# Scores in two blocks over four banks, with the output projection between them, in the attention of a token tower with routed experts

## The chip, the cores and the metric

One Trainium2 chip, one core. The metric is the device time in microseconds (us) of one execution, from the runs of the kernel on the chip; lower is better.

## The reference

8 x 256 tokens of width 192 go through three steps: a token embedding (three convolutions over one-hot classes, then a layer norm), an attention over the batch with positive features, and a mixture of 8 experts (top 2) beside a shared network. Everything is float32. The attention, to which the change belongs:

```python
q = elu(x @ Wq) + 1          # x: layer norm of the embedding, 4 heads of 64
k = elu(x @ Wk) + 1
v = x @ Wv
num[t] = q[t] . sum(s <= t) k[s] v[s]      # over each sequence of 256 tokens, per head
den[t] = max(q[t] . sum(s <= t) k[s], 1e-6)
h = h + ((num / den) @ Wo) * sigmoid(x @ Wg)
```

Then `h = h + alpha * shared(x3) + (1 - alpha) * routed(x3)`, x3 being the layer norm of the new h.

## The kernel before

The 2048 tokens are 16 tiles of 128, in 4 groups of 4 tiles (a group is two sequences). The kernel writes out the order of each engine's instructions by hand, and all waits between engines are semaphores. Each engine runs its own function `attention(g, before, more)` once for each group: group 0, a loop over groups 1 and 2, and group 3 by itself. While group g is attended to, the next group's embedding is made and normalised, and the results of the group before are finished.

TensorE in a group: `keys_queries` in two halves (float32 split in high and low parts, five products each), `embed` for the next group, `turns` (transposes of the weighted values of the group before), `values_gates`, `output` (output projection of the group before, into banks 6 and 7), and then the heads. `scores(g, n)` gives heads n and n + 1 in banks 4 and 5, with the keys in the partitions. `weighted(g, n)` multiplies them with the values, which carry a column of ones, so that numerator and denominator come out together. Between them come the `transposes` of the next group's normalised rows, and in group 3 `transposes3`, the transposes of the expert stage's input. Product banks, `product_bank(n)`, are banks 6, 7, 2 and 3.

ScalarE evicts: `feature_parts` makes x + 1 in `xp1` and exp(x) in `ex`, of which VectorE's `features` takes max(min(exp(x), 1), x + 1). `heads` copies scores to one of four buffers `sT`. `high_chunk` rounds a third of the next expert weights to their high part, from `stage` to `wgu`; `high` and `high3` evict transposes.

GpSimd: `affine` masks the diagonal blocks of one `sT`; `rsqrt(k, g)` raises a variance to the power -0.5, k = 0 for the embedding, 1 for the attention's norm, 2 for the expert stage's; `low_chunk` subtracts the high part of a weight chunk from `stage`. Chunks of a group are subtracted at the start of the next one, three in a row. When they are, SyncE loads the next into `stage`.

VectorE makes the one-hot rows, features, statistics, norms, the division by the denominator (`divide(g, b)`, b the sequence), `gated` (gate times output projection), `residual` (`h<-gt,h`), and the low parts `low` and `low3` of transposed rows. `divide(g, 0)` frees banks 6 and 7 for the next group's first keys and queries, `divide(g, 1)` banks 2 and 3 for the second.

After the groups come the router, the choice of experts, a scatter of the rows by GpSimd (32 indirect DMAs), and 13 rounds of experts. The shared network fills TensorE during the scatter.

## Time and profile before

| | us |
|---|---|
| median of 3 runs | 339.22 (337.56 to 341.49) |
| profiled execution, device time | 338.29 |
| its span, first to last instruction | 336.3 |
| TensorE busy | 285.9 (85%) |
| VectorE busy | 195.2 (58%) |
| ScalarE busy | 144.2 (43%) |
| GpSimd busy | 134.8 (40%) |

The busy shares are averages over stages that have different limits; what counts for this change is read in the stretch of the groups, 21 to 136 us. Engines: PE is TensorE (PEld its weight loads), DVE VectorE, ACT ScalarE, POOL GpSimd, SP SyncE. In a timeline, "x4" merges four instructions, and the bracket gives the idle time before and what ended it. PEclk is the clock granted to TensorE: 1.00 is 2.4 GHz, 0.50 is 1.2 GHz.

### The profile page before, as it was taken

How to read it: one execution, taken by the hardware profiler on the slowest of the kernel's cores; microseconds unless marked ns; L12 is line 12 of the kernel's file. 1: busy time of each engine (PE TensorE's matmuls, PEld its weight loads, DVE VectorE, ACT ScalarE, POOL GpSimd, SP SyncE). 2: the span in 40 equal slices, each digit the busy share in tenths (PEclk: the TensorE clock that was granted, in tenths of full speed). 3: DMA queues.
4: the chain of work that ended last, by engine and by line, in shares of the span. 5: the costliest groups of instructions: out<-in, count | busy, mean ns of one | idle time of the engine just before them, and what ended most of it. 6: DMA issues, size and time to landing. Idle time of an engine off the chain costs nothing.

```text
span 336.3 us, 5732 instructions
## 1 busy us (share of the span) xinstructions
PE 285.9 (85%) x1702; PEld 254.4 (76%) x1703; DVE 195.2 (58%) x535; ACT 144.2 (43%) x331; POOL 134.8 (40%) x149
## 2 busy tenths in 40 slices
PE   1759799879898856999789999768998999999990
PEld 1747679768787746686668898668998999998890
DVE  3845785888689574174974523125555655662395
ACT  3228646737546720614611202113665665653250
POOL 0411651546238550010427777600345345455152
PEclk9979999997999985899979999959999999999997
DMA  6999050005004102300102222232224224211593
GB/s 192 252 202 222 5 161 7 1 1 140 0 2 99 41 2 79 132 0 3 27 21 73 79 74 83 71 85 56 69 75 131 82 82 123 79 58 60 173 317 99
DMA packets 25163, 29.06 MB, mean 86 GB/s; under 512 B 3175, under 2 KB 21178, under 8 KB 25142
## 3 DMA queue, kind: packets, MB, share of 16 engines
q1 hardware_dynamic: 21624, 21.72, 24.6%
q0 software_dynamic: 3408, 7.00, 6.0%
q8 instruction: 12, 0.20, 0.3%
q10 hardware_dynamic: 110, 0.08, 0.1%
q14 instruction: 9, 0.07, 0.1%
HBM read 16.36 MB, written 12.42 MB: 86 GB/s over the span
## 4 chain that ended last, share of the span: by engine, by line
PE 60%; DVE 15%; issue 8%; POOL 6%; DMA 5%; ACT 3%; SPq 1%; DVEq 0%; POOLq 0%; ACTq 0%
PE bank L1336 11%; PE bank L1203 8%; PE bank L1354 6%; PE bank L1147 5%; PE bank L1140 5%; POOL sorted_x L464 4%; PE bank L1103 3%; PE bank L1157 3%; PE bank L1221 3%; PE bank L1115 3%; DMA wgu<-routed 2%; DVE h L1057 2%; DVE stat L690 2%; PE bank L1176 2%; PE bank L1113 1%
## 5 line engine op out<-in xcount | busy, mean ns | idle before, releaser
L473 POOL DMA_INDIRECT routed<-ys,dest x39 | 38.0, 974 | 57.9 <-ACT ys L648 27.3
L1203 PE MATMUL bank<-x3t,wgu 128*128 128x512 f32 x240 | 59.9, 406 | 0.0
L1203 PEld LDWEIGHTS bank<-x3t,wgu 128*128 128x128 f32 x240 | 45.7, 193 | 10.4
L398 POOL TENSOR_TENSOR rstd<-var_eps,half_neg 128x4 f32<-128x4 f32 (+1 forms) x12 | 13.2, 1096 | 75.4 <-DVE var_eps L695 75.4
L602 ACT ACTIVATE sg<-bank 128x512 f32<-128x512 f32 x24 | 14.3, 598 | 61.2 <-PE bank L1203 61.2
L464 POOL DMA_INDIRECT sorted_x<-x,pos x32 | 31.5, 983 | 15.8 <-issue 15.5
L791 DVE TENSOR_TENSOR hid<-bank,sg 128x512 f32<-128x512 f32 x24 | 16.6, 690 | 35.1 <-ACT sg L602 31.6
L1221 PE MATMUL bank<-wsdn,hid 128*128 128x192 f32 x192 | 34.2, 337 | 0.0
L1221 PEld LDWEIGHTS bank<-wsdn,hid 128*128 128x128 f32 x192 | 33.2, 198 | 0.6
L1140 PE MATMUL bank<-xt,wqk 128*128 128x512 f32 x80 | 23.0, 442 | 4.9 <-DVE weighed L746 4.5
L1021 DVE TENSOR_TENSOR hs<-bank,sgs 128x192 f32<-128x192 f32 x39 | 14.0, 358 | 21.3 <-ACT sgs L641 20.7
L411 POOL TENSOR_TENSOR wgu<-stage,wgu 128x768 f32 (+1 forms) x12 | 23.5, 1978 | 3.3 <-ACT wgu L560 3.3
L1354 PEld LDWEIGHTS bank<-wdn,hsT 128*128 128x128 f32 x195 | 24.2, 190 | 0.3 <-issue 0.3
L1354 PE MATMUL bank<-wdn,hsT 128*128 x195 | 24.4, 277 | 0.0
L1140 PEld LDWEIGHTS bank<-xt,wqk 128*128 128x128 f32 x80 | 16.1, 210 | 10.4 <-DVE weighed L746 5.6
L1336 PE MATMUL bank<-wgu,xst_odd 128*128 x90 | 18.8, 349 | 3.4 <-issue 3.4
L1336 PE MATMUL bank<-wgu,xst_even 128*128 x105 | 21.6, 348 | 0.0
L1115 PE MATMUL bank<-vp,sT 128*128 128x65 f32 x128 | 21.3, 293 | 0.0
L404 POOL TENSOR_SCALAR_AFFINE_SELECT sT<-sT 128x256 f32<-128x256 f32 x32 | 14.3, 467 | 16.3 <-ACT sT L540 16.2
L540 ACT ACTIVATE sT<-bank 128x384 f32<-128x384 f32 x32 | 13.9, 488 | 15.4 <-PE bank L1103 15.4
L641 ACT ACTIVATE sgs<-bank 128x192 f32<-128x192 f32 x39 | 12.9, 332 | 16.4 <-PE bank L1336 16.1
L517 ACT ACTIVATE xp<-bank 128x512 f32<-128x512 f32 x16 | 9.6, 599 | 21.9 <-PE bank L1140 18.6
(156 smaller groups left out, 560.6 us busy)
## 6 DMA issues: line engine op xcount, KB each, us to landing
stage<-w_gu_dram SPq DMA_DIRECT2D x12, 384.0 KB, 3.3
sorted_x<-zero SPq DMA_DIRECT2D x1, 3763.5 KB, 24.2
xs<-sorted_x SPq DMA_DIRECT2D x39, 96.5 KB, 2.2
wgu<-routed SPq DMA_DIRECT2D x8, 384.0 KB, 7.0
stage<-w_dn_dram SPq DMA_DIRECT2D x4, 384.0 KB, 4.7
out_dram<-h SPq DMA_DIRECT2D x16, 96.0 KB, 2.1
ids<-windows_dram SPq DMA_DIRECT2D x4, 198.0 KB
routed<-ys,dest POOLq DMA_INDIRECT x39
```

Source lines behind the costliest of these rows:

```text
L404: pool.affine_select(out=diag, in_=diag, compare_op=ALU.is_ge, fill=0.0, base=0, pattern=[[0, 2], [1, P]], channel_multiplier=-1).then_inc ...
L411: pool.tensor_tensor(wgu[:, 1::2, at], stage[:, j, :, :], wgu[:, 0::2, at].bitcast(F32), ALU.subtract).then_inc(s_glo, 1)
L464: pool.indirect_dma_start(out=sorted_x, out_offset=bass.IndirectOffsetOnAxis(ap=pos[:, k, t:t + 1].bitcast(U32), axis=0), in_=x3[:, t, :], ...
L473: pool.indirect_dma_start(out=routed, out_offset=bass.IndirectOffsetOnAxis(ap=dest[:, odd, j:j + 1].bitcast(U32), axis=0), in_=ys[:, odd, ...
L791: dve.tensor_tensor(hid[:, m, :], bank[3 + 2 * (m % 2)][:, :], sg[:, m % 2, :], ALU.mult).then_inc(s_hid, 1)
L1115: mm = pe.matmul(product_bank(2 * b + 1)[:, at], sT[:, n % 4, P + kt * P:2 * P + kt * P], vp[:, 2 * b + kt, hd, :], start=kt == 0, stop=kt ...
L1140: mm = pe.matmul(product_bank(m)[:, :], w, x, start=k == 0, stop=k == 4)
L1147: mm = pe.matmul(product_bank(t)[:, 0:448], x, w, start=k == 0, stop=k == 4)
L1203: mm = pe.matmul(bank[2 + 2 * (m % 2) + k][:, :], w, x, start=n == 0, stop=n == 4)
L1221: mm = pe.matmul(shared_at(g, t), hid[:, m, t * P:(t + 1) * P], wsdn[:, m, :], start=m == 0, stop=m == HTILES - 1)
L1336: mm = pe.matmul(bank[2 + j][:, 0:CHUNK], x, w, start=n == 0, stop=n == 4)
L1354: mm = pe.matmul(down_bank(j, not more), x, w, start=n == 0, stop=n == 4)
```

## The change

- Scores go to four banks, 0, 1, 4 and 5, and to eight buffers `sT`, one for each head. The first two pairs are computed before the output projection, the other two behind it; then four heads are weighted, the transposes done, and the other four weighted. In group 3 `transposes3(1)` stands behind the last head.
- The output projection writes to banks 2 and 3 in every group, not 6 and 7.
- ScalarE's exponentials are written over their input in its bank; the buffer `ex` goes. `features` reads the bank, and `values_gates` waits for the features of a bank and not for its exponential.
- ScalarE makes the three high chunks of a group together, behind the fourth eviction.
- GpSimd: `rsqrt(2, ...)` of a group before is moved from behind the masks to behind the low chunks of a later group; masks 0 to 3 lie before `rsqrt(1)`, 4 to 7 behind it. In group 3 one low chunk lies between the masks, two behind `rsqrt(2, 2)`.
- VectorE: the one-hot rows are made one group earlier, behind the statistics of the embedding; the statistics of the expert stage come behind the features of a later group; `gated` is in one piece behind the statistics of the norm; `divide(g, 0)` comes before `low(g + 1)`.
- The loops over groups of GpSimd and VectorE are written out.

```diff
         xp1 = sa("xp1", [P, 2, GN])
-        ex = sa("ex", [P, 2, GN])
         vp = sa("vp", [P, GT, HEADS, HD + 1])
-        sT = sa("sT", [P, 4, 384])
+        sT = sa("sT", [P, 8, 384])
...
+        def score_bank(n):
...
+            return bank[(0, 1, 4, 5)[n % 4]]
...
             def affine(g, n):
...
                 wait_apart(pool, s_ev, 8 * g + n + 1)
-                diag = sT[:, n % 4, :].rearrange("p (b q) -> p b q", q=P)[:, 0::2, :]
+                diag = sT[:, n, :].rearrange("p (b q) -> p b q", q=P)[:, 0::2, :]
                 pool.affine_select(out=diag, in_=diag, compare_op=ALU.is_ge, fill=0.0, base=0,
...
                         low_chunk(g - 1, j)
+                if g >= 2:
+                    rsqrt(2, g - 2)
                 if more:
                     rsqrt(0, g + 1)
+                for n in range(4):
+                    affine(g, n)
+                if more:
+                    rsqrt(1, g + 1)
+                else:
+                    low_chunk(g, 0)
+                for n in range(4, 8):
+                    affine(g, n)
                 if not more:
-                    low_chunk(g, 0)
-                for n in range(8):
-                    affine(g, n)
-                    if n == 3 and not more:
-                        low_chunk(g, 1)
-                    if n == 3 and more:
-                        rsqrt(1, g + 1)
-                    if n == 4 and not more:
-                        rsqrt(2, g - 1)
-                if before and more:
                     rsqrt(2, g - 1)
+                    low_chunk(g, 1)
+                    low_chunk(g, 2)
...
             rsqrt(1, 0)
-            attention(0, False, True)
-            with pool.Fori(1, GROUPS - 1) as g:
-                attention(g, True, True)
-            attention(GROUPS - 1, True, False)
-            low_chunk(GROUPS - 1, 2)
+            for g in range(GROUPS):
+                attention(g, g > 0, g < GROUPS - 1)
             rsqrt(2, GROUPS - 1)
...
                     act.activation(xp1[:, m % 2, :], product_bank(m)[:, :], ACT.Copy, bias=1.0).then_inc(s_act, 1)
-                    act.activation(ex[:, m % 2, :], product_bank(m)[:, :], ACT.Exp).then_inc(s_act, 1)
+                    act.activation(product_bank(m)[:, :], product_bank(m)[:, :], ACT.Exp).then_inc(s_act, 1)
...
-            def heads(g, more):
+            def heads(g, before, more):
+                if before:
+                    act.wait_ge(s_pv, 8 * g)
                 for n in range(8):
                     act.wait_ge(s_sc, 8 * g + n + 1)
-                    if n >= 4:
-                        act.wait_ge(s_pv, 8 * g + n - 3)
-                    act.activation(sT[:, n % 4, :], bank[4 + n % 2][:, 0:384], ACT.Copy).then_inc(s_ev, 1)
-                    if n == 7 and more:
-                        high(g + 1)
-                    if n == 3 and not more:
-                        high3(0)
-                    if n in (1, 3, 5) and more or n == 1:
-                        high_chunk(g, n // 2 if more else 2)
-                    if n == 7 and not more:
-                        high3(1)
-                if not more:
+                    act.activation(sT[:, n, :], score_bank(n)[:, 0:384], ACT.Copy).then_inc(s_ev, 1)
+                    if n == 3:
+                        for j in range(LANES):
+                            high_chunk(g, j)
+                if more:
+                    high(g + 1)
+                else:
+                    high3(0)
+                    high3(1)
                     high3(2)
...
             def turned(g):
...
                 values_gates(g)
-                if not more:
-                    high_chunk(g, 0)
-                    high_chunk(g, 1)
-                heads(g, more)
+                heads(g, before, more)
...
             def features(g, pair):
...
                     dve.wait_ge(s_act, 8 * g + 2 * m + 2)
-                    dve.scalar_tensor_tensor(out=(kphi, qphi)[m % 2][:, pair, :], in0=ex[:, m % 2, :], scalar=1.0,
+                    dve.scalar_tensor_tensor(out=(kphi, qphi)[m % 2][:, pair, :], in0=product_bank(m)[:, :], scalar=1.0,
                                              in1=xp1[:, m % 2, :], op0=ALU.min, op1=ALU.max).then_inc(s_phi, 1)
...
-            def gated(g, tiles=range(GT), last=False):
+            def gated(g, tiles=range(GT)):
                 for t in tiles:
                     dve.wait_ge(s_wo, 2 * g + t // 2 + 1)
-                    b = bank[(2 if last else 6) + t // 2]
+                    b = bank[2 + t // 2]
...
+            def next_onehot(g):
+                dve.wait_ge(s_win, 16 * g)
+                make_onehot(g)
...
+            def statistics3(g):
+                wait_apart(dve, s_res, GT * (g + 1))
+                statistics(2, g, lambda t: tile_of(h, g, t)[:, 0, :], 1e-5)
...
             def attention(g, before, more):
-                if more:
-                    dve.wait_ge(s_win, 16 * g + 16)
-                    make_onehot(g + 1)
                 if before:
...
                 features(g, 1)
+                if g >= 2:
+                    statistics3(g - 2)
                 if more:
...
                     statistics(0, g + 1, lambda t: emb[:, t, :], 1e-12)
-                if not more:
+                    if g + 2 < GROUPS:
+                        next_onehot(g + 2)
+                    scaled_by_gamma(g + 1)
+                    embedding_norm(g + 1)
+                    statistics(1, g + 1, lambda t: tile_of(h, g + 1, t)[:, 0, :], 1e-5)
+                else:
                     normed3(0)
...
                 if before:
-                    gated(g - 1, (0, 1))
+                    gated(g - 1)
                 if more:
-                    scaled_by_gamma(g + 1)
-                if before:
-                    gated(g - 1, (2, 3))
-                if more:
-                    embedding_norm(g + 1)
-                    statistics(1, g + 1, lambda t: tile_of(h, g + 1, t)[:, 0, :], 1e-5)
                     normed(g + 1)
...
                     residual(g - 1)
+                if not more:
+                    statistics3(g - 1)
+                divide(g, 0)
                 if more:
                     low(g + 1)
-                divide(g, 0)
-                if before:
-                    wait_apart(dve, s_res, GT * g)
-                    statistics(2, g - 1, lambda t: tile_of(h, g - 1, t)[:, 0, :], 1e-5)
...
             dve.wait_ge(s_const, 4)
-            attention(0, False, True)
-            with dve.Fori(1, GROUPS - 1) as g:
-                attention(g, True, True)
+            next_onehot(1)
+            for g in range(GROUPS - 1):
+                attention(g, g > 0, True)
             dve.wait_ge(s_cst, 48)
...
             logits(0)
-            gated(GROUPS - 1, last=True)
+            gated(GROUPS - 1)
             residual(GROUPS - 1)
...
-            def scores(g, n):
+            def scores(g, n, more):
...
                 b, pair = n // 4, n // 2 % 2
-                if n >= 2:
-                    pe.wait_ge(s_ev, 8 * g + n)
                 if n == 0:
                     pe.wait_ge(s_phi, 4 * g + 4)
+                    if more:
+                        pe.wait_ge(s_emb, GT * (g + 2))
+                elif n == 2:
+                    wait(pe, s_oT, 2 * g)
+                else:
+                    pe.wait_ge(s_ev, 8 * g + n - 2)
                 for kt in range(2):
...
                         r = slice(odd * HD, odd * HD + HD)
-                        mm = pe.matmul(bank[4 + odd][:, kt * S:kt * S + S - kt * P], kphi[r, pair, o:o + P],
+                        mm = pe.matmul(score_bank(n + odd)[:, kt * S:kt * S + S - kt * P], kphi[r, pair, o:o + P],
                                        qphi[r, pair, o:b * S + S], start=True, stop=True)
...
                 pe.wait_ge(s_mask, 8 * g + n + 1)
-                pe.matmul(product_bank(2 * b)[:, at], sT[:, n % 4, 0:P], vp[:, 2 * b, hd, :], start=True, stop=True)
+                if n == 0:
+                    pe.wait_ge(s_vg, 8 * g + 8)
+                if n == 4:
+                    wait(pe, s_wog, GT * g)
+                pe.matmul(product_bank(2 * b)[:, at], sT[:, n, 0:P], vp[:, 2 * b, hd, :], start=True, stop=True)
                 for kt in range(2):
-                    mm = pe.matmul(product_bank(2 * b + 1)[:, at], sT[:, n % 4, P + kt * P:2 * P + kt * P],
+                    mm = pe.matmul(product_bank(2 * b + 1)[:, at], sT[:, n, P + kt * P:2 * P + kt * P],
                                    vp[:, 2 * b + kt, hd, :], start=kt == 0, stop=kt == 1)
...
             def values_gates(g):
                 for t in range(GT):
-                    pe.wait_ge(s_act, 8 * g + 2 * t + 2)
+                    pe.wait_ge(s_phi, 4 * g + t + 1)
                     for k, (x, w) in enumerate(pieces(xt, wvg, slice(0, 448), slice(t * P, (t + 1) * P))):
...
-                        pe.wait_ge(s_vg, 8 * (g + 1) + (2, 4)[t // 2])
+                        pe.wait_ge(s_vg, 8 * (g + 1) + (6, 8)[t // 2])
                     for k in range(2):
-                        mm = pe.matmul(bank[(2 if last else 6) + t // 2][:, (t % 2) * D:(t % 2 + 1) * D], oT[:, k, t * P:(t + 1) * P],
+                        mm = pe.matmul(bank[2 + t // 2][:, (t % 2) * D:(t % 2 + 1) * D], oT[:, k, t * P:(t + 1) * P],
                                        wo[:, k, :], start=k == 0, stop=k == 1)
...
                 values_gates(g)
+                scores(g, 0, more)
+                scores(g, 2, more)
                 if before:
                     output(g - 1, False)
-                for n in range(0, 8, 2):
-                    scores(g, n)
-                    if n == 6 and more:
-                        transposes(g + 1)
-                    if n in (2, 6) and not more:
-                        transposes3(n // 4)
-                    if n >= 2:
-                        if n == 2:
-                            pe.wait_ge(s_vg, 8 * g + 8)
-                            if before:
-                                pe.wait_ge(s_wog, GT * g)
-                        weighted(g, n - 2)
-                        weighted(g, n - 1)
-                weighted(g, 6)
-                weighted(g, 7)
+                scores(g, 4, more)
+                scores(g, 6, more)
+                for n in range(4):
+                    weighted(g, n)
+                pe.wait_ge(s_ev, 8 * g + 6)
+                if more:
+                    transposes(g + 1)
+                else:
+                    transposes3(0)
+                for n in range(4, 8):
+                    weighted(g, n)
+                if not more:
+                    transposes3(1)
```

## Rows read from the trace of the kernel before

**Rows 1.** Stretches: length; busy PE, PEld, DVE, ACT, POOL (count); PEclk, DMA

```profile
45.17:70.30 25.13, 23.24 (x157) 20.49 (x157) 18.09 (x56) 15.38 (x35) 7.31 (x11) 1.00 0.17 48
70.30:98.67 28.37, 24.85 (x157) 21.77 (x157) 22.35 (x66) 15.68 (x37) 12.84 (x14) 0.94 0.15 42
98.67:135.50 36.83, 28.43 (x168) 25.32 (x169) 24.84 (x65) 15.57 (x34) 17.13 (x16) 0.84 0.21 62
```

**Rows 2.** Timeline of TensorE: start us, us, line, tiles, [idle before <-who]

```profile
41.10 0.66 PE L1086 MATMUL bank<-ident,xn 128*128 128x128 f32 x4 [1.39 <-DVE xn L718]
...
48.16 2.57 PE L1140 MATMUL bank<-xt,wqk 128*128 128x512 f32 x10 [0.45 <-DVE weighed L746]
...
60.50 0.92 PE L1103 MATMUL bank<-qphi,kphi 64*128 64x256 f32 x8 [0.95 <-ACT sT L540]
...
74.82 3.75 PE L1140 MATMUL bank<-xt,wqk 128*128 128x512 f32 x10 [1.96 <-DVE weighed L746]
...
84.17 2.76 PE L1157 MATMUL bank<-wo,oT 128*128 128x192 f32 x16
...
124.22 1.09 PE L1166 MATMUL bank<-ident,x 128*128 128x128 f32 x4 [3.74 <-DVE x3t L780]
...
133.93 1.09 PE L1166 MATMUL bank<-ident,x 128*128 128x128 f32 x4 [2.75 <-DVE x3t L780]
...
221.52 0.87 PE L1324 MATMUL bank<-ident,xs 128*128 128x128 f32 x3 [5.11 <-DMA xs<-sorted_x]
```

**Rows 3.** Timeline of VectorE, same columns

```profile
39.55 1.49 DVE L718 TENSOR_SCALAR xn<-h,mv,rstd 128x192 f32<-128x192 f32 x4 [1.13 <-POOL rstd L398]
42.42 0.69 DVE L723 TENSOR_TENSOR xt<-bank,xt 128x512 fp32r<-128x512 f32 x1 [1.38 <-ACT xt L509]
43.15 0.68 DVE L725 TENSOR_TENSOR xt<-bank,xt 64x512 fp32r<-64x512 f32 x1
...
44.36 0.76 DVE L746 TENSOR_TENSOR weighed<-bank,rec 128x256 f32<-128x256 f32 x2
45.03 1.91 DVE L681 TENSOR_SCALAR onehot<-ids,cls 99x512 fp32r x1
...
53.33 1.14 DVE L690 BATCH_NORM_STATS2 stat<-emb 128x6 f32<-128x192 f32 x4 [0.67 <-ACT emb L504]
...
57.54 0.62 DVE L755 SCALAR_TENSOR_TENSOR gt<-gt,bank 128x192 f32 x2 [2.34 <-PE bank L1157]
...
66.09 1.15 DVE L763 SCALAR_TENSOR_TENSOR h<-gt,h  x4
...
73.11 0.49 DVE L681 TENSOR_SCALAR onehot<-ids,cls 99x512 fp32r x1 [0.55 <-issue]
...
75.93 2.32 DVE L731 SCALAR_TENSOR_TENSOR qphi<-ex,xp 128x512 f32<-128x512 f32 x1
```

**Rows 4.** Timeline of GpSimd; the last row from a narrow stretch

```profile
32.21 1.01 POOL L398 TENSOR_TENSOR rstd<-var_eps,half_neg 128x4 f32<-128x4 f32 x1 [13.79 <-DVE var_eps L695]
...
38.51 1.01 POOL L398 TENSOR_TENSOR rstd<-var_eps,half_neg 128x4 f32<-128x4 f32 x1 [1.83 <-DVE var_eps L695]
39.49 1.82 POOL L404 TENSOR_SCALAR_AFFINE_SELECT sT<-sT 128x256 f32<-128x256 f32 x4
41.28 5.38 POOL L411 TENSOR_TENSOR wgu<-stage,wgu 128x768 f32 x3
55.28 1.01 POOL L398 TENSOR_TENSOR rstd<-var_eps,half_neg 128x4 f32<-128x4 f32 x1 [8.62 <-DVE var_eps L695]
...
73.65 6.28 POOL L411 TENSOR_TENSOR wgu<-stage,wgu 128x768 f32 x3
...
75.42 2.29 POOL L411 TENSOR_TENSOR wgu<-stage,wgu 128x768 f32 x1
```

**Rows 5.** Two stretches at half clock, columns as in rows 1

```profile
75.90:79.30 3.40, 3.40 (x12) 2.83 (x11) 3.40 (x3) 1.70 (x4) 3.40 (x2) 0.50 0.63 141
123.70:137.10 13.40, 10.13 (x44) 8.90 (x45) 7.08 (x14) 2.38 (x4) 2.98 (x5) 0.50 0.37 129
```

## Prediction

> **What bounds the kernel now.** First the busy time by stage [rows 1]: the three groups of attention that start at 45.17, 70.30 and 98.67 us last 25.1, 28.4 and 36.8 us (the third up to the router), and TensorE works in 23.2, 24.9 and 28.4 of them, part of that at half clock. At full clock one group is thus some 23.2 us of TensorE work, and whatever is above it is a stall or a low clock. Then TensorE's timeline [rows 2] for the stalls. In every group it stands 0.95 us at the second scores, because both score banks still wait for ScalarE. Before the second keys and queries it stands 0.45 to 1.96 us for `weighed`, VectorE's division. In the last group it stands 3.74 us and 2.75 us before `transposes3(1)` and `transposes3(2)`: VectorE sits in order at `divide(3, 0)` and at `divide(3, 1)` before it reaches `low3`. Behind the stage, the rows of tokens come 5.11 us later than TensorE wants them (221.52 us), behind a scatter that starts when the router's chain is through. TensorE's work under the scatter moves with the router, so a microsecond won before the router is a microsecond of the span. VectorE [rows 3] and GpSimd [rows 4] are read last, for what they hold up in each other.
>
> **What the change does, on TensorE.** Two pairs of scores go into four banks, so the first pair's eviction is hidden by the second pair, and the second's by the output projection (2.76 us) [rows 2]. The 0.95 us stall goes, four times. Eight buffers take away `s_pv` between evictions. `transposes3(1)` goes behind the last products, so it no longer stands in front of four heads.
>
> **The exponential in its bank.** No row shows ScalarE writing to a bank. The nearest are its activations out of a bank into SBUF, inside the features' chain, and I take no difference; the bounds are 0.1 us either way for the last exponential of a group, 0.4 us over four. The Trainium skill ("ScalarE: Activation LUTs", Step-by-step: what each stage is for) says that ScalarE reaches PSUM faster than SBUF; by that it would be a small gain, inside these 0.4 us. VectorE's features then read one operand from a bank. Their time stays: `xt<-bank,xt` took 0.69 us at the same width [rows 3]. What changes is who can block them. While GpSimd runs its three subtractions `wgu<-stage,wgu` (a train of 5.38 to 6.28 us) [rows 4], an operation of VectorE with two SBUF tensors waits for the end of the one in progress: `qphi` took 2.32 us and `onehot` 1.91 us; `xt<-bank,xt` and `weighed<-bank` under the same kind of train took 0.69 and 0.76 for two [rows 3]. GpSimd's second subtraction took 2.29 us and not 1.8 [rows 4]: exactly one operation of VectorE passes between two of GpSimd's. The features become free of this, but for TensorE that changes nothing, as their end lay behind embedding and transposes.
>
> **Where the trains go.** Before, GpSimd stands at `rsqrt(2, g-1)` behind its last mask, so in groups 2 and 3 the train falls on the features, where TensorE doesn't feel it. Now that wait stands behind the train. The train starts with the last mask, and there VectorE comes to `residual(g-1)`: four operations `h<-gt,h` of 0.29 us, two SBUF tensors each, and behind them in its order `divide(g, 0)`, for which the next keys and queries wait. This is what I price with care. The Trainium skill ("GPSIMD Engine Reference", 1. Specifications) states the same sharing for instructions of VectorE with two SBUF inputs or a two-port mode; that puts `residual` among those that wait, for which no row here has a whole train.
>
> **Group 0.** Statistics, `rsqrt`, normalisation are the same chain; `next_onehot` (0.49 us where it is alone) [rows 3] now runs as `rsqrt(0)` asks for its operands: between 0 and 0.49, I take 0.4. The stall before the transposes (41.10 us) only becomes longer. First keys and queries of group 1: 45.2 us, as before; the second no longer wait 0.45 us for a division that stands behind a blocked `onehot` [rows 2, 3].
>
> **Group 1, from its start.** The statistics come 5.17 us behind the second keys and queries (48.16 to 53.33) [rows 2, 3], which start at 2.57: 7.7. `rsqrt(0)` starts 1.95 later (53.33 to 55.28) and takes 1.01, with the one-hot's 0.4: 11.05. From its end to that of `rsqrt(1)` were 6.3 us in group 0 (33.22 to 39.52) [rows 4]: 17.35, call it R. The gated products (two halves of 0.62) [rows 3] fit under `rsqrt(1)`. Then masks 4 to 7 take 1.82 and the normalisation beside them 1.49, as at 39.5 us [rows 3, 4]; `residual` alone takes 1.15. The train starts at R + 1.8, `residual` at R + 1.5 and would end at R + 2.65. One operation is through, the other three pass behind one subtraction each: 1.8 + 3 x 1.8 + 2 x 0.2 + 0.3 = R + 7.9. `divide(1, 0)` is 1.2 more (from the end of 43.15's operation to 45.12): 26.45 us, where TensorE was ready at 23.2. Group 2 starts at 45.2 + 26.45 = 71.65 us (70.30 before).
>
> **Group 2.** `low` now lies behind the division: 0.65 us of small waits inside the first keys and queries, hidden on VectorE. Features end at 7.7, `statistics3(0)` is 1.85 (1.95 for the same operations, less GpSimd's answer): 9.55; + 1.95 + 1.0 + 6.3 gives R = 18.8; + 7.9 + 1.2 = 27.9. Group 3 starts at 99.55 us (98.67 before).
>
> **Group 3.** TensorE: 23.2 + 0.65 - 0.4 (no embedding) = 23.4 to the end of the last product, `transposes3(1)` to 24.5. VectorE: `residual(2)` ends 16.95, statistics 18.95, `rsqrt(2, 2)` 20.2, then two subtractions to 23.85. `normed3(2)`, ready at 22.3, is blocked until then and ends 25.05; `divide(3, 1)` 26.25, `low3(1)` 27.65. `transposes3(2)` starts at 99.55 + 27.65 = 127.2 us; before it was 133.93 [rows 2]: 6.7 us gained. The masks 4 to 7 lie behind `low_chunk(3, 0)`, ready near 18.3 and wanted at 20.7: nothing.
>
> **The clock.** Behind the 1.96 us of idle, TensorE had half its clock from 75.9 to 79.3 us; behind the 3.74 us, from 123.7 to 137.1 [rows 5]. The new stalls before groups 2 and 3 are 3.3 and 3.8 us. A low phase of 3.4 us costs half its length, 1.7 us; I take one for each stall, 3.4 us together (bounds: none, and rival 3). From 133.93 us on the kernel before had 3.2 us at half clock; the changed one, which falls anew in its idle time there, has perhaps 4.6: 0.7.
>
> **Sum.** -6.7 + 3.4 + 0.7 = -2.6 us against the profiled execution's 338.29 (span 336.3 and 2.0 around it): 335.7. The median of the runs shown is 0.9 above it: 336.6 us. Unrolling GpSimd's and VectorE's loops saves an issue gap of about half a microsecond each way or costs as much in fetching code: 0.
>
> **Rivals.**
> 1. *The residual isn't blocked* (the train starts late, or short operations slip between). Then group 1 is 23.2 us, group 2 has R = 18.1, waits 0.3 for the normalisation, 23.5, and group 3 reaches `transposes3(2)` at 27.0: 45.2 + 23.2 + 23.5 + 27.0 = 118.9, a gain of 15.0, less 0.7: 324.9 us with the median's 0.9. For it: 0.3 us operations were never seen under a train. Against: the 0.55 us that `qphi` needed were won only once per subtraction.
> 2. *Two blocked instead of three*: R + 5.9. Groups start at 69.65 and 95.55, `transposes3(2)` at 123.2: -10.7 + 1.7 + 0.7 = -8.3, so 330.9.
> 3. *Slower: the half clock stays.* Place: from the stall before group 2. If a low phase lasts the 13.4 us of 123.7 to 137.1 instead of 3.4, keys and queries run low throughout (5.1 more, 1.7 of it counted: +3.4 in each of two groups; what follows them hides in the division's stall), and the last four heads and transposes with +2.5 as at 124 to 131 us. -2.6 + 6.8 + 2.5 = +6.7: 345.9. It decides where an idle time is above some 3 us and what follows is no better than it was at 124 us. Against: what follows here is keys and queries, and behind 75.9 us these brought the clock back in 3.4 us.
>
> **Chances.** Forecast 0.48, rival 2 0.13, rival 1 0.17, rival 3 0.14, and 0.08 for something that gives half and no change. About 1% (335.8 and 342.6) is what a measurement of this kernel can tell. The forecast's own range is 331.6 (no cost of the clock, the banks' 0.4) to 340; a bit under half of it lies below 335.8: 0.21 + 0.13 + 0.17 + 0.04 = 0.55 faster, 0.31 the same, 0.14 slower. The range leaves out rival 3: 324 to 340.5.
>
> **What would show it.** In the changed trace: four score pairs with no stall between, only an output projection; features of 0.69 us everywhere; of `h<-gt,h` in groups 1 and 2 three operations of about 2 us; TensorE idle 3 to 4 us before the first keys and queries of groups 2 and 3, released by `weighed`; `transposes3(2)` 3 to 7 us earlier. I am wrong if `residual` lasts 1.2 us, or if the gain of the last group is given back between router and scatter.

## The result, and the profile after

The changed kernel took 339.90 us (median of 20 runs, 336.61 to 342.12), the kernel before 337.82 us (median of 20 runs beside them, 332.82 to 344.21). The ratio is 1.0117, with a 95% interval of 1.008 to 1.0153: slower by 1.2%, where 336.6 us and a small gain had been forecast. The profiled execution took 339.42 us, span 337.7 us, against 338.29 and 336.3 before. (Ratios here and below are formed from undisturbed runs alone, so they can differ from the quotient of two medians; the profiled execution before, 1.6% above the fastest of its kernel, is not among these runs.)

First the stretches from one group's first keys and queries to the next, and from the last of them to the router; columns as in rows 1.

```profile
21.50:50.12 28.62, 22.93 (x134) 20.12 (x133) 15.07 (x45) 14.95 (x34) 10.38 (x13) 0.80 0.57 118
50.12:77.43 27.31, 23.95 (x158) 21.38 (x157) 20.72 (x54) 15.27 (x35) 11.15 (x13) 0.94 0.19 52
77.43:106.16 28.73, 24.13 (x157) 21.24 (x157) 23.23 (x65) 15.51 (x37) 11.99 (x14) 0.92 0.15 42
106.16:136.46 30.30, 26.59 (x169) 23.32 (x169) 21.55 (x67) 15.73 (x34) 10.70 (x13) 0.89 0.19 68
```

The second to the fourth answer to the three of [rows 1]. Counted from group to group, and in group 3 up to `transposes3(2)` (133.93 us before [rows 2], 135.11 after), group 0's start being 21.26 us before:

| us | before | forecast | after | miss |
|---|---|---|---|---|
| group 0 | 23.91 | 23.9 | 28.62 | +4.7 |
| group 1 | 25.13 | 26.45 | 27.31 | +0.9 |
| group 2 | 28.37 | 29.6 | 28.73 | -0.9 |
| group 3 to `transposes3(2)` | 35.26 | 29.35 | 28.95 | -0.4 |
| sum | 112.67 | 109.3 | 113.61 | +4.3 |

The forecasts of groups 2 and 3 are its 27.9 and 27.65 us with 1.7 us each for the clock. The last group gains its six microseconds; group 0, forecast to change nothing, gives 4.7 of them back, groups 1 and 2 another 2.5. Behind `transposes3(2)` the span goes on for 202.4 us before and 202.6 after: a term of 0.7 us for the clock was forecast there.

TensorE in group 0, and below it the rows that answer to those of [rows 2] at 60.50, 74.82 and 133.93 us; columns: start us, us, line, tiles, [idle before <-who]:

```profile
37.40 0.61 PE L1126 MATMUL bank<-vp,sT 128*128 128x65 f32 x4
43.40 1.09 PE L1089 MATMUL bank<-ident,xn 128*128 128x128 f32 x4 [5.39 <-DVE xn L716]
44.28 1.06 PE L1092 MATMUL bank<-ident,xn 128*64 128x128 f32 x4
45.13 0.53 PE L1124 MATMUL bank<-vp,sT 128*128 128x65 f32 x2
45.46 1.06 PE L1126 MATMUL bank<-vp,sT 128*128 128x65 f32 x4
...
50.12 2.48 PE L1151 MATMUL bank<-xt,wqk 128*128 128x512 f32 x5
...
61.78 1.58 PE L1110 MATMUL bank<-qphi,kphi 64*128 64x256 f32 x16
63.29 2.87 PE L1168 MATMUL bank<-wo,oT 128*128 128x192 f32 x16
66.08 1.58 PE L1110 MATMUL bank<-qphi,kphi 64*128 64x256 f32 x16
...
77.43 2.96 PE L1151 MATMUL bank<-xt,wqk 128*128 128x512 f32 x6 [3.36 <-DVE weighed L744]
...
98.99 0.65 PE L1089 MATMUL bank<-ident,xn 128*128 128x128 f32 x4 [1.16 <-DVE xn L716]
...
106.16 2.04 PE L1151 MATMUL bank<-xt,wqk 128*128 128x512 f32 x4 [3.45 <-DVE weighed L744]
...
135.11 0.85 PE L1177 MATMUL bank<-ident,x 128*128 128x128 f32 x4 [3.71 <-DVE x3t L778]
```

The scores run as said: sixteen products, output projection, sixteen products, no idle time between them. (In group 0, which has no projection, 0.30 us are left at 33.50 us.) The stalls before groups 2 and 3 are 3.36 and 3.45 us, released by `weighed`. What is new stands before the transposes of group 0: 5.39 us of idle instead of 1.39 [rows 2], and behind them `transposes(1)` and four heads at half clock, a head taking 1.28 us (45.46 to 46.74) where it takes 0.67 a few microseconds earlier. The stretch of those rows shows the clock level in its seventh number:

```profile
43.40:50.10 6.70, 6.70 (x32) 6.56 (x33) 2.34 (x5) 1.19 (x2) 5.07 (x3) 0.50 0.52 126
```

VectorE's timeline tells who keeps the transposes waiting, and the issues on SyncE's queue below it why:

```profile
31.37 0.17 DVE L693 TENSOR_SCALAR var_eps<-mv 128x4 f32<-128x4 f32 x1
35.42 0.49 DVE L679 TENSOR_SCALAR onehot<-ids,cls 99x512 fp32r<-99x512 int32 x1 [3.89 <-DMA ids<-windows_dram]
35.83 1.40 DVE L701 SCALAR_TENSOR_TENSOR emb<-emb,mv,gam 128x192 f32<-128x192 f32 x4
```

```profile
7.00 0.43 SPq L337 DMA_DIRECT2D sorted_x<-zero  x1
17.36 5.53 SPq L349 DMA_DIRECT2D stage<-w_gu_dram  x3
23.00 0.41 SPq L345 DMA_DIRECT2D ids<-windows_dram  x1
```

`next_onehot(2)` asks at 31.5 us for token windows whose load was issued at 23.00 us and landed at 35.4, queued behind the zero fill of 3763.5 KB (issued at 7.00, landed 24.1 us later) and three chunks of weights. Before, the same rows were first wanted at 45.03 us, by the blocked `onehot` of [rows 3]. Everything in VectorE's order stands behind this wait: normalisation, statistics, `xn`, transposes.

The residual of group 1, on VectorE and GpSimd, from the whole stretch and, for single operations, from narrow ones:

```profile
70.22 5.99 DVE L761 SCALAR_TENSOR_TENSOR h<-gt,h 128x192 f32<-128x192 f32 x4
76.13 0.22 DVE L738 TENSOR_SCALAR den<-bank 128x4 f32<-128x4 f32 x2
```

```profile
70.22 1.96 DVE L761 SCALAR_TENSOR_TENSOR h<-gt,h 128x192 f32<-128x192 f32 x1
```

```profile
70.16 5.57 POOL L414 TENSOR_TENSOR wgu<-stage,wgu 128x768 fp32r<-128x768 f32 x3
```

Four operations take 5.99 us where they took 1.15 [rows 3]; in group 2 they take 5.98. The single row shows an addition that lasts as long as the subtraction beside it. A free addition is 0.29 us: 5.99 us are three of 1.96 us, about a subtraction each, and one of 0.35.

### The profile page after: what moved, and what is told of

The parts are those of the page before. It is cut to its first block, busy times and chain, and to the rows that moved or that the text cites. A ratio compares the mean times of both kernels' runs of the same rounds, so it can differ in the third digit from the quotient of the medians.

```text
span 337.7 us, 5617 instructions
## 1 busy us (share of the span) xinstructions
PE 288.6 (85%) x1702; PEld 257.2 (76%) x1703; DVE 195.7 (58%) x535; ACT 144.0 (43%) x331; POOL 132.8 (39%) x149
## 4 chain that ended last, share of the span: by engine, by line
PE 61%; DVE 17%; issue 9%; POOL 7%; DMA 2%; ACT 1%; SPq 0%; POOLq 0%; DVEq 0%; ACTq 0%
PE bank L1214 12%; PE bank L1347 11%; PE bank L1151 8%; PE bank L1365 7%; PE bank L1158 5%; POOL sorted_x L466 4%; DVE h L761 3%; PE bank L1232 3%; DVE h L1060 3%; POOL rstd L401 2%; DVE xn L716 2%; PE bank L1187 2%; PE bank L1110 2%; PE bank L1168 2%; PE bank L1126 2%
## 5 line engine op out<-in xcount | busy, mean ns | idle before, releaser
L475 POOL DMA_INDIRECT routed<-ys,dest x39 | 37.9, 972 | 58.3 <-ACT ys L646 27.8
L1214 PEld LDWEIGHTS bank<-x3t,wgu 128*128 128x128 f32 x240 | 45.8, 193 | 10.5
L401 POOL TENSOR_TENSOR rstd<-var_eps,half_neg 128x4 f32<-128x4 f32 x12 | 13.4, 1116 | 94.1 <-DVE var_eps L693 94.1
L1151 PE MATMUL bank<-xt,wqk 128*128 128x512 f32 x80 | 25.7, 488 | 6.8 <-DVE weighed L744 6.8
L1151 PEld LDWEIGHTS bank<-xt,wqk 128*128 128x128 f32 x80 | 18.8, 244 | 12.8 <-issue 3.9
L414 POOL TENSOR_TENSOR wgu<-stage,wgu 128x768 fp32r<-128x768 f32 x12 | 21.9, 1843 | 0.2 <-ACT wgu L561 0.2
L1347 PEld LDWEIGHTS bank<-wgu,xst_odd 128*128 128x128 f32 x90 | 15.2, 188 | 4.9 <-issue 4.9
L1126 PEld LDWEIGHTS bank<-vp,sT 128*128 128x128 f32 x128 | 18.6, 210 | 0.0
## 6 DMA issues: line engine op xcount, KB each, us to landing
sorted_x<-zero SPq DMA_DIRECT2D x1, 3763.5 KB, 24.1
```

The lines of the kernel that those rows point to most:

```text
L401: pool.tensor_tensor(out, var, half_neg[:, :], ALU.pow).then_inc(s_rs[k], 1)
L414: pool.tensor_tensor(wgu[:, 1::2, at], stage[:, j, :, :], wgu[:, 0::2, at].bitcast(F32), ALU.subtract).then_inc(s_glo, 1)
L475: pool.indirect_dma_start(out=routed, out_offset=bass.IndirectOffsetOnAxis(ap=dest[:, odd, j:j + 1].bitcast(U32), axis=0), in_=ys[:, odd, ...
L1126: mm = pe.matmul(product_bank(2 * b + 1)[:, at], sT[:, n, P + kt * P:2 * P + kt * P], vp[:, 2 * b + kt, hd, :], start=kt == 0, stop=kt == 1)
L1151: mm = pe.matmul(product_bank(m)[:, :], w, x, start=k == 0, stop=k == 4)
L1214: mm = pe.matmul(bank[2 + 2 * (m % 2) + k][:, :], w, x, start=n == 0, stop=n == 4)
```

## Experiments

Each stands beside runs of the kernel before on the same chip, and the first time of each pair is the edited kernel's median, the second that of the kernel before. "Start" is the first keys and queries of a group, and lengths are counted from group 0's start. The changed kernel was not run beside them, and the median of the kernel before differs between the chips by 3 us (337.61 to 340.72); whole times compared with the changed kernel's 339.90 are as rough as that, so the argument goes by the lengths of groups. Each length is from one profiled execution.

**The one-hot further back.** Behind the second statistics instead of the first; nothing else.

```
-                    if g + 2 < GROUPS:
-                        next_onehot(g + 2)          # behind statistics(0)
...
+                    if g + 2 < GROUPS:
+                        next_onehot(g + 2)          # behind statistics(1)
```

> The changed kernel with one edit: VectorE makes the one-hot rows of group g + 2 behind the statistics of the norm and not ahead of the scaling by gamma. Theory A (in group 0 VectorE stands 3.89 us for the token windows, whose load lies behind the 3.7 MB zero fill, and TensorE falls to half clock behind the longer idle time): the first keys and queries of group 1 start at some 45.2 us and not at 50.12, the idle time before the transposes of group 1 is some 3 us and not 5.39, and the whole is 4 to 5 us below the changed kernel, 0.98 to 0.99 of its time. Rival B (the loss comes from the new order of TensorE's work, which puts the idle time into one lump): the start of group 1 stays above 48 us and the time within 1 us.

336.76 us against 338.58, ratio 0.9963 (0.9888 to 1.0038); span 334.8. Group 0 lasts 26.20 us instead of 28.62, and no wait for a DMA is left ahead of the normalisation. TensorE still stands 2.97 us before the transposes (`[2.97 <-DVE xn L716]` at 41.52), and its clock is still 0.50 behind them:

```profile
41.50:48.10 6.60, 6.58 (x32) 6.45 (x32) 2.34 (x6) 1.19 (x2) 5.08 (x3) 0.50 0.50 127
```

So the wait was worth 2.4 us, and group 0 has a second loss beside it: the start of group 1 is at 48.23 us, where 45.2 was expected with the wait gone and over 48 under the rival. The transposes now start 19.49 us behind group 0's start, no later than before (19.84); from there to the next keys and queries it is 6.7 us, as in the changed kernel, and was 4.07 before. In these traces the second loss lies behind the transposes (the part ahead of them is taken up again below).

**The train behind the residual.** Experiments 2 and 3 were run beside the first.

```
+                    wait(pool, s_res, GT * (g - 1))    # ahead of the train, in each group
```

> The changed kernel with one edit: GpSimd waits for the residual of group g - 2 before the three subtractions that open its group g, so that they start behind it. Theory A (three of four residual operations are blocked by one subtraction each): h<-gt,h takes 1.2 us for four in groups 1 and 2 and not 5.99, TensorE's idle time before the keys and queries of groups 2 and 3 (3.36 and 3.45 us) goes, and the half clock behind it too; group 3's third transposes start some 10 us earlier, at 124 to 126 us and not at 135.11. Rival C (the stall is taken over by something else on VectorE, as GpSimd's subtractions now fall on the low parts and divisions): idle times of over 2 us stay and the gain is below 4 us.

329.28 us against 338.58, ratio 0.9748 (0.9666 to 0.983); 10.6 us below the changed kernel. The same three places as above, VectorE and GpSimd, then TensorE:

```profile
68.66 1.15 DVE L762 SCALAR_TENSOR_TENSOR h<-gt,h 128x192 f32<-128x192 f32 x4
69.73 0.22 DVE L739 TENSOR_SCALAR den<-bank 128x4 f32<-128x4 f32 x2
```

```profile
69.89 5.41 POOL L414 TENSOR_TENSOR wgu<-stage,wgu 128x768 fp32r<-128x768 f32 x3 [1.27 <-DVE h L762]
```

```profile
71.91 0.61 PE L1127 MATMUL bank<-vp,sT 128*128 128x65 f32 x4
72.32 3.92 PE L1152 MATMUL bank<-xt,wqk 128*128 128x512 f32 x16
```

The residual takes 1.15 us, the division follows, and the keys and queries follow the last head without a stall and at full clock. Groups 1 to 3 last 24.25, 23.51 and 26.78 us instead of 27.31, 28.73 and 28.95: 10.5 us for a wait of 1.27 us on GpSimd, whose train nobody wants soon. Group 0 stays at 28.26. `transposes3(2)` starts at 122.61 us, a little earlier than the 124 to 126 expected.

**Both.**

> The changed kernel with both edits (one-hot rows behind the statistics of the norm, subtractions behind the residual). If the two causes are all that stood between the blind forecast of an unblocked residual and the result, the gains add to some 15 us: third transposes at 118 to 121 us, device time 322 to 327 us. If they overlap, or the gain is lost behind the router, 328 to 333.

327.97 us against 338.58, ratio 0.9709 (0.964 to 0.9779), at the edge between the two ranges expected. Lengths 26.82, 23.73, 23.47 and 26.77 us up to `transposes3(2)` (121.82 us, 118 to 121 expected): 12.8 us less than in the changed kernel, where the two edits alone gave 3.4 and 10.8, so they nearly add up; of the span it is 11.3. Of stalls above 1.2 us the trace has two left between group 0's start and the router, 2.97 us before group 0's transposes, with half clock behind it, and 3.71 before `transposes3(2)`.

**The early one-hot in the kernel before.** Its loop over the groups was written out on VectorE, and `onehot(g+2)` moved to where the change puts it.

```
+                    if g + 2 < GROUPS:
+                        next_onehot(g + 2)          # behind statistics(0), in the kernel before
```

> The kernel before with this one part of the change: one-hot rows made one group earlier, behind the statistics of the embedding. Theory A: VectorE waits some 2 to 4 us for the windows in group 0, the transposes of group 1 start 2 us later, at 43.4, and part of the last heads runs at half clock: 2.5 to 5 us slower at the start of group 1 (47.7 to 50 instead of 45.17), some of it won back in the 0.45 us stall of the second keys and queries. Rival B: no more than 1 us, since the loss needs the change's order on TensorE.

340.31 us against 338.58, ratio 1.0059 (0.9982 to 1.0135). Group 0 grows from 23.9 to 29.7 us:

```profile
33.44 0.74 DVE L681 TENSOR_SCALAR onehot<-ids,cls 99x512 fp32r<-99x512 int32 x1 [1.68 <-DMA ids<-windows_dram]
```

```profile
33.49 4.30 POOL L404 TENSOR_SCALAR_AFFINE_SELECT sT<-sT 128x256 f32<-128x256 f32 x4 [0.64 <-ACT sT L540]
```

```profile
37.13 0.44 PE L1116 MATMUL bank<-vp,sT 128*128 128x65 f32 x2 [1.64 <-POOL sT L404]
```

The wait is there without the rest of the change, shorter in this execution, and with a low clock in group 0 (0.73 from 21 to 51 us, against 0.94). Up to `transposes3(2)` 3.9 of these 5.8 us are left (116.5 us from group 0's start against 112.7). As a price of this step alone it isn't a clean one, and the low clock came another way than in the changed kernel: VectorE's late scaling and layer norm fell together with GpSimd's first masks, four of which took 4.30 us (four took 1.82 in [rows 4]); TensorE stood 1.64 us for them and ran at half clock from 37.9 to 50.6 us without a gap.

**The zero fill behind the windows.** The changed kernel with the fill issued behind the load of the third group's windows.

```
-            sp.dma_start(sorted_x..., zero...).then_inc(s_zx, 16)   # ahead of the loop
...
+                if g == 1:      # behind the load of ids for group 2
+                    sp.dma_start(sorted_x..., zero...).then_inc(s_zx, 16)
```

> The changed kernel with one edit on SyncE: the 3.7 MB zero fill is issued behind the load of group 2's windows and not ahead of the weights and windows. Theory: that load's 12.4 us (23.0 to 35.4) come from the fill ahead of it in the queues; without it the windows land before 30 us, VectorE's 3.89 us of idle time ahead of the one-hot rows go, and group 1 starts where it does in e1, 2 us earlier than 50.12. Rival: the weights' loads alone take the queues, and the wait stays above 2 us.

```profile
28.78 0.17 DVE L693 TENSOR_SCALAR var_eps<-mv 128x4 f32<-128x4 f32 x1
28.86 0.48 DVE L679 TENSOR_SCALAR onehot<-ids,cls 99x512 fp32r<-99x512 int32 x1
30.24 1.71 DVE L701 SCALAR_TENSOR_TENSOR emb<-emb,mv,gam 128x192 f32<-128x192 f32 x4 [0.90 <-POOL rstd L401]
```

The one-hot is at its early place and waits for nothing; group 0 lasts 26.1 us, as in the first experiment. That names the fill as what the windows were behind. The time says less: 337.58 us against 340.72, while the ratio formed as above is 1.0109 (1.0036 to 1.0181), and the span behind `transposes3(2)` was 205.5 us here; so only the length of group 0 is used.

**Group 0's idle time filled.** Both edits, and products of zeros into a bank that nobody reads, ahead of `transposes(1)`.

```
+                    if not before:
+                        for _ in range(14):
+                            pe.matmul(bank[2][:, 0:D], zero[:, 0:P], zero[:, 0:D], start=True, stop=True)
```

> e3_both with one addition: 14 products of zeros into a free bank on TensorE, in group 0 between the first four weighted heads and the transposes of group 1, where it stood idle for 3 us and then ran the last four heads at half clock. Theory A (behind the windows' wait, what remains lost in group 0 is the clock): the fill keeps the full clock, the last four heads take 2.7 us again and not 5, group 1 starts at 45 to 46 us and the time falls by 2 to 2.5 us. Rival D (the time of those heads is set by something else, or the clock falls anyway): no more than 0.5 us.

325.5 us against 337.61, ratio 0.9698 (0.9591 to 0.9806). The fourteen took 4.77 us, 0.34 each, more than the 2.97 us that were to be filled, and the transposes waited for them; even so group 0 lasts 24.9 us instead of 26.8, and its last four heads take 0.67 us each. This profiled execution was the slowest of the four (328.61 us): in it TensorE fell to half clock in group 2 as well (0.54 from 88.48 to 94.70 us), behind only 1.17 us of idle time before the transposes, and that group lasted 26.2 us instead of 23.5.

**The same before `transposes3(2)`.** Eighteen more into bank 4.

> e5 and 18 more products of zeros between the second and the third transposes of the expert stage's input, where TensorE stands idle for 3.7 us. Theory A: the transposes and router products behind it keep the full clock, another 1 to 2 us. Rival: those products are ordered behind VectorE's and ScalarE's evictions anyway, and at most 0.5 us comes out.

325.26 us against 337.61, ratio 0.9706 (0.9605 to 0.9807): no better than the one before. The eighteen took 6.02 us where 3.71 were idle; what the clock gave back behind them (the router's first five products 1.40 us instead of 2.17) the surplus took. 

**Shorter fills.** Eight and eleven.

> e6 with fills of the right length: in e5 and e6 one product of zeros took 0.34 us and not 0.18, so that 14 of them ran 1.8 us beyond the idle time of group 0, and 18 ran 2.2 us beyond that of group 3. Now 8 and 11. Theory: the clock stays full as in e6 and the 1.8 and 2.2 us come back, 321 to 324 us. Rival: the shorter fills let the clock fall again, 325 to 328.

322.98 us against 340.72, ratio 0.9517 (0.9442 to 0.9593); span 321.9, the fastest of all and 17 us below the changed kernel.

```profile
39.18 2.82 PE L1257 MATMUL bank<-zero 128*128 128x192 f32 x16
42.25 0.66 PE L1090 MATMUL bank<-ident,xn 128*128 128x128 f32 x4 [0.25 <-DVE xn L717]
42.75 0.60 PE L1093 MATMUL bank<-ident,xn 128*64 128x128 f32 x4
43.18 0.33 PE L1125 MATMUL bank<-vp,sT 128*128 128x65 f32 x2
43.35 0.61 PE L1127 MATMUL bank<-vp,sT 128*128 128x65 f32 x4
```

```profile
21.48:45.78 24.30, 23.75 (x149) 20.55 (x149) 15.67 (x45) 14.83 (x34) 9.25 (x13) 0.91 0.53 105
45.78:67.89 22.11, 22.11 (x159) 20.10 (x158) 16.83 (x55) 15.23 (x35) 9.93 (x13) 1.00 0.20 58
67.89:91.38 23.49, 22.32 (x159) 20.17 (x158) 18.32 (x65) 15.47 (x37) 11.76 (x15) 1.00 0.19 51
91.38:118.18 26.80, 26.64 (x184) 23.91 (x184) 21.46 (x65) 15.27 (x33) 13.76 (x15) 1.00 0.29 89
```

The transposes are at full clock (0.66 us against 1.09), from them to the next start it is 3.5 us against 6.7, and group 0 is down to 24.30. Without its own first keys and queries, which ran at a lower clock here, group 0 is 17.3 us long, as in the kernel before (17.4; see below). Group 1 gains another 1.6 over the kernel without fills (22.11 against 23.73): there the half clock had reached into its keys and queries.

**Two score banks.** Both edits, with the scores in banks 4 and 5 alone. The wait for the turned values of the group before (`s_oT`) moves from the second pair of scores to the first with it.

```
-            return bank[(0, 1, 4, 5)[n % 4]]
+            return bank[4 + n % 2]
...
-                    pe.wait_ge(s_ev, 8 * g + n - 2)
+                    pe.wait_ge(s_ev, 8 * g + n)
```

> e3_both with one part of the change undone: all scores in banks 4 and 5 again, each pair waiting for the eviction of the one before. Theory: 0.95 us more before the second and the fourth pair of each group; in groups 1 to 3 both lie on TensorE's path, in group 0 a later idle time hides them: 4 to 6 us slower than e3_both. Rival: VectorE's chain and not TensorE's order sets the length of groups 2 and 3, and at most 2 us is lost.

```profile
60.13 0.92 PE L1110 MATMUL bank<-qphi,kphi 64*128 64x256 f32 x8
62.07 0.92 PE L1110 MATMUL bank<-qphi,kphi 64*128 64x256 f32 x8 [1.01 <-ACT sT L543]
```

329.13 us against 340.72, ratio 0.9723 (0.9646 to 0.9801). The old stall is back, twice in groups 1 to 3 and three times in group 0 (0.95, 0.96 and 2.03 us, half clock behind the last), and `transposes3(2)` stands 105.7 us behind group 0's start where it stood 100.8 with four banks. The time was only some 1 us more than with four banks, on another chip; behind `transposes3(2)` this execution took 201.4 us and that one 204.6. So the four banks are worth 4.9 us before the router, 3.0 of them in groups 1 to 3 (4 to 6 had been expected of the whole), and what of that reaches the end is not settled by this pair.

**The exponential in SBUF.** Both edits, the exponentials written to `ex` as in the kernel before.

> e3_both with one part of the change undone: the exponentials go to their own buffer in SBUF again, and the values and gates wait for them and not for the features. Theory: the time of ScalarE's operation is the same in both places, and the subtractions end as the features begin, so one feature is blocked for at most half a microsecond: within 1 us of e3_both. Rival: the exponential in its bank is what the gain of e3_both needs, over 2 us slower.

329.66 us against 337.61, ratio 0.9858 (0.9723 to 0.9993), beside 327.97 with the bank. ScalarE takes 0.59 us for the exponential either way. So the small gain from writing to the bank, which the prediction allowed for, does not show. In this kernel the features lie under the train again in places, but only one was held up, by 0.1 us (`kphi` 0.80). The trace is 2.2 us longer before the router than that of both edits, with half clock in group 2 behind 1.15 us of idle time (0.50 from 87.61 to 94.30 us). Nothing found in VectorE or ScalarE explains more than 0.1 us; within what two chips can tell apart, the place of the exponential is worth 0 to 2 us.

**`transposes3(1)` moved in the kernel before.** This part of the change alone: behind the last products.

```
-                    if n in (2, 6) and not more:
-                        transposes3(n // 4)
+                    if n == 2 and not more:
+                        transposes3(0)
...
+                if not more:
+                    transposes3(1)
```

> The kernel before with this one part of the change: in group 3 the second transposes of the expert stage's input stand behind the last four weighted heads. Theory: the 3.74 us of idle time and the half clock on these heads (5.2 us instead of 2.7) go, VectorE then needs 3 to 4 us for division and low parts before the third transposes: these start 5 to 6.5 us earlier, at 127.5 to 129 us, and the whole gains as much, 0.981 to 0.986. Rival: the wait only moves, the half clock comes later on router products, and less than 2 us is left.

335.96 us against 337.61, ratio 0.9971 (0.9918 to 1.0025): no difference clear of the noise, where 5 to 6.5 us had been expected. `transposes3(2)` stands 110.6 us behind group 0's start instead of 112.7. The 3.74 us of [rows 2] are gone from before the transposes and stand before the heads instead:

```profile
125.16 0.69 PE L1113 MATMUL bank<-vp,sT 128*128 128x65 f32 x2 [2.92 <-POOL sT L404]
```

```profile
123.73 1.01 POOL L398 TENSOR_TENSOR rstd<-var_eps,half_neg 128x4 f32<-128x4 f32 x1 [3.54 <-DVE var_eps L695]
124.70 1.14 POOL L404 TENSOR_SCALAR_AFFINE_SELECT sT<-sT 128x256 f32<-128x256 f32 x3
```

GpSimd has `rsqrt(2, g-1)` ahead of the last three masks, and waits 3.54 us for its operands; the heads wait for the masks, and the half clock follows (126 to 132 us). In the changed kernel the masks come first in GpSimd's order, and the same heads follow each other without a gap; so the move can pay there and not by itself.

## Why the prediction was wrong

*The step that failed* is the one on group 0: "Statistics, `rsqrt`, normalisation are the same chain; `next_onehot` [...] between 0 and 0.49, I take 0.4", with "First keys and queries of group 1: 45.2 us, as before" and a stall that "only becomes longer". Measured +4.7 us, which alone turns the 3.3 us that the forecast gained up to `transposes3(2)` into a loss. It has two main parts, of nearly the same size.

1. 2.4 us are the wait for the token windows (28.6 to 26.2 and 26.1 us in two kernels that remove it in different ways; 28.26 to 26.82 with the train moved, where group 0's first keys and queries were 0.7 us slower in the second trace). The prediction moved `next_onehot` by its duration and did not follow its operand: that the load came behind the zero fill, and when it landed. The DMA issues of the kernel before pointed to it: the fill, issued at 6.98 us, took 24.2 us to land, and the load of the windows was issued at 22.52 us. The duration itself was the smaller matter: in group 1, beside `rsqrt(0)`, it held that up by 0.17 us (1.18 against 1.01), where 0.4 had been taken.
2. 2.6 us are half clock on narrow work (6.7 against 4.07 us behind the transposes, with the wait removed). The idle time that the kernel before has in two pieces in group 0 (0.95 us at the second scores, 1.39 at the transposes) and at full clock is now one of 2.97 us or more. Filled with zero products, it leaves 3.5 us behind the transposes. The forecast gave a price to such idle times before groups 2 and 3 and none to this one, though it said itself that it would become longer; the row for the right price was there, the narrow work of 123.70 to 137.10 at 0.50 [rows 5].

The two come to 5.0 us, more than the 4.7 measured, because the traces before and after differ in one thing more. Group 0's own first keys and queries ran at a partly low clock, and by a different amount in every trace:

```profile
21.26 6.48 PE L1140 MATMUL bank<-xt,wqk 128*128 128x512 f32 x20 [0.34 <-ACT xt L509]
```

```profile
21.50 5.62 PE L1151 MATMUL bank<-xt,wqk 128*128 128x512 f32 x20
```

The first is the kernel before, the second the changed one. Without them group 0 is 17.4 us long before and 23.0 after, and 20.6 with the wait removed. So the step cost 5.6 us: 2.4 for the wait, 2.6 behind the transposes, and 0.5 ahead of them (from the end of those products to the transposes it is 13.4 us before and 13.9 with the wait removed; some of it is in `h`, `rsqrt(1)` and `xn`, each held up by 0.1 to 0.2 us). That 4.7 us and not 5.6 were measured is luck of the traces.

*The residual* was priced rightly: three of four additions held up, 5.99 and 5.98 us (forecast 6.4), stalls of 3.36 and 3.45 us (3.3 and 3.8). With the train moved away, the groups last 24.25, 23.51 and 26.78 us, which is rival 1's 23.2, 23.5 and 27.0 but for half clock left over in the first. The Trainium skill ("GPSIMD Engine Reference", 1. Specifications) has GpSimd and VectorE share their interfaces to SBUF, with contention for VectorE's instructions that have two inputs there. The trace agrees, with 5.99 us against 1.15.

*The clock* in groups 2 and 3, 1.7 us each, was of about the right size. The twenty products of keys and queries behind the two stalls took 6.42 and 7.29 us, where at full clock they take 4.81 to 5.14: 1.3 to 1.6 us and 2.2 us. That group 2 came out 0.9 under the forecast and group 3 0.4 lies in VectorE's chain, which was forecast some 0.5 to 0.9 us too long in each group. Group 1 came out 0.9 over it, because group 0 hands its half clock on: its keys and queries took 6.39 us, 1.6 more than at full clock (23.73 to 22.11 us for the group when that is removed), and the forecast had nothing for this. Rival 3, half clock that stays, is what happened, but in group 0 and not where it was put.

*TensorE's own work* was set at 23.2 us for a group; without stalls and at full clock it is 22.1.

*What did as forecast*: no stall between scores, features of 0.69 us throughout, no cost of the exponential in its bank, the last group shorter by 6.3 us (forecast 5.9 with its clock term), nothing given back between router and scatter. Of the signs listed, one did not come: `transposes3(2)` was to be 3 to 7 us earlier and was 1.2 us later. The two signs of being wrong both look at other places than group 0, and neither came.

Where the gain of the change went, then: 6.3 us in group 3 became -4.7 (group 0), -2.2 (group 1) and -0.4 (group 2). Two small edits bring it out: 328.0 us, and 323.0 with the fills. Not settled: the part behind `transposes3(2)`, which lasts from 200.9 to 205.7 us over all these executions with no edit in it. It is as large as some of the differences above and is why these go by the stages ahead of it. Not settled either is what decides the clock behind a short idle time. Before the transposes of group 2 TensorE stood 1.15 to 1.17 us in nine of the traces; in six of them it kept the full clock behind it, in three (group 0's idle time filled, the exponential in SBUF, the zero fill behind the windows) it fell to half, and group 2 was some 3 us longer for it in the first two.

## What to carry to other kernels

When a step moves forward in an engine's order, look up when its operands land, not only what it costs: a load that was hidden by some 10 us of slack (35.4 against 45.03) becomes a wait for all that is queued ahead of it. Idle time of TensorE ahead of narrow work can cost more than its own length, by the clock: 2.6 us more here behind 2.97 us, and nothing behind the 0.95 and 1.39 us of the kernel before. Fill it with products that end before the operand comes; too many of them take back what the clock gives. A wait added to an engine with time to spare (1.27 us on GpSimd) can be worth ten on the path, when it keeps a long train of two-operand work off another engine's short operations.

## What the runs showed of the hardware

- One addition of VectorE, 0.29 us when alone, passed per subtraction of GpSimd of 1.8 to 1.9 us, as had been read from longer operations; short ones were not treated better. VectorE's `xt<-bank,xt`, with an operand in a bank, kept its 0.69 us beside the same train (45.16 us in the changed kernel).
- Behind idle times of 2.97 to 5.39 us in group 0, in five of the six traces that have such a stall, TensorE ran at half clock through transposes and four heads, 6.6 to 6.7 us of unbroken work (busy 6.70 of 6.70), and into the products behind. In the sixth (exponential in SBUF) the transposes behind 2.96 us of idle were still at full clock (0.63 us) and only the heads at half, and the next keys and queries began 5.8 us later. With eight or fourteen zero products in the idle time all of it ran at full clock, in all three traces.
- Shorter idle times did both: full clock behind 1.39 us (two traces) and behind 1.15 to 1.17 us (six), half clock behind 1.15 to 1.17 us (three), 1.64 and 2.03 us (one each). Behind the 1.64 us 12.7 us of unbroken narrow work ran at 0.50.
- A zero product of 192 columns took 0.34 us: two matmul records of some 0.17.
- 198 KB issued at 23.00 us landed 12.4 us later, behind a fill of 3763.5 KB with 24.1 us of its own.
- ScalarE's exponential of 128x512 took 0.59 us from bank to bank and from bank to SBUF.
